# Another order of the first period on ScalarE and VectorE in a two-layer decoder kernel

**Profiler page.** The page is one execution under the profiler, slowest core; times in us unless marked ns, Lnnn a source line. Parts: engine busy times, 40 slices in busy tenths (PEclk is TensorE's granted clock), DMA queues, the critical chain, the costliest instruction groups (busy, mean ns, idle before and its releaser), DMA issues.

```text
span 684.9 us, 11182 instructions
## 1 busy us (share of the span) xinstructions
PE 536.6 (78%) x3380; PEld 392.9 (57%) x3380; DVE 404.1 (59%) x1300; ACT 284.1 (41%) x665; POOL 192.8 (28%) x187
## 2 busy tenths in 40 slices
PE   2598977657887998714888999898966799999970
PEld 1285663555655887613676667667643467666650
DVE  4457879798463433367648656959346455555545
ACT  2646665454241655421202246271720345555540
POOL 1102212725262555503122000214044032322330
PEclk9859999876888999956799599999986899999995
DMA  7910000404012222296000000000122111111107
GB/s 231 289 54 1 0 1 1 141 21 134 0 41 75 74 75 75 63 321 280 0 1 0 1 1 1 17 16 28 29 94 54 38 41 43 40 48 40 43 24 184
DMA packets 45053, 44.89 MB, mean 66 GB/s; under 512 B 8148, under 2 KB 40037, under 8 KB 44269
## 3 DMA queue, kind: packets, MB, share of 16 engines
q1 hardware_dynamic: 34917, 31.16, 15.4%
q0 software_dynamic: 4544, 9.35, 4.3%
q10 hardware_dynamic: 5536, 3.68, 1.9%
HBM read 31.79 MB, written 12.38 MB: 64 GB/s over the span
## 4 chain that ended last, share of the span: by engine, by line
PE 36%; DVE 13%; ACT 2%; issue 2%; DMA 2%; POOL 1%; SPq 0%; POOLq 0%; DVEq 0%; ACTq 0%
PE psum L1966 5%; PE psum L1980 5%; PE psum L1967 5%; PE psum L1793 3%; PE psum L1710 3%; PE psum L1973 3%; PE psum L1762 2%; DVE conv_idft L2154 2%; PE psum L1803 2%; DVE x L2428 1%; PE psum L1746 1%; PE psum L1832 1%; PE psum L1820 1%; DVE xat_rxT L2303 1%; PE psum L1720 1%
## 5 line engine op out<-in xcount | busy, mean ns | idle before, releaser
L2460 POOL DMA_INDIRECT slot_rows<-xat_xn_all,xat_slot_i x32 | 30.7, 961 | 130.8 <-DVE xat_slot_i L2224 122.2
L2466 POOL DMA_INDIRECT outputs<-xat_xn,kT x39 | 37.2, 954 | 97.2 <-DVE xat_xn L2418 97.2
L2039 ACT ACTIVATE arena<-psum 128x512 f32<-128x512 f32 x64 | 32.9, 611 | 58.8 <-PE psum L1793 58.6
L1411 POOL DMA_INDIRECT outputs<-first_o,arena x39 | 37.7, 967 | 40.0 <-DVE first_o L1336 40.0
L2407 DVE TENSOR_SCALAR arena<-psum 128x512 f32<-128x512 f32 x39 | 27.0, 692 | 30.5 <-PE psum L1966 30.5
L2116 ACT ACTIVATE arena<-arena 128x512 f32<-128x512 f32 x39 | 24.6, 630 | 45.3 <-DVE arena L2407 45.3
L2412 DVE TENSOR_TENSOR arena<-arena,psum 128x512 f32<-128x512 f32 x39 | 26.8, 687 | 27.3 <-ACT arena L2116 26.4
L1980 PE MATMUL psum<-ffn_down,arena 128*128 x312 | 41.4, 276 | 0.6 <-DVE xat_xn L2418 0.6
L2154 DVE TENSOR_REDUCE conv_idft<-psum 128x4 f32<-128x1024 f32 x32 | 37.4, 1209 | 7.5 <-PE psum L1762 7.1
L1966 PE MATMUL psum<-ffn_up,xat_qT 128*128 x78 | 40.9, 607 | 0.0
L1967 PE MATMUL psum<-ffn_up,xat_qT 128*128 x78 | 40.5, 601 | 0.0
(11 more groups left out here) (387 smaller groups left out, 1342.8 us busy)
## 6 DMA issues: line engine op xcount, KB each, us to landing
ffn_up<-in_ffn_up SPq DMA_DIRECT2D x1, 4096.0 KB, 16.0
arena<-slot_rows SPq DMA_DIRECT2D x39, 64.5 KB, 1.8
kT<-slot_rows SPq DMA_DIRECT2D x39, 64.5 KB, 1.8
kT<-in_ctx SPq DMA_DIRECT2D x1, 2048.0 KB, 9.1
arena<-in_ctxT SPq DMA_DIRECT2D x4, 512.0 KB, 6.4
arena<-outputs SPq DMA_DIRECT2D x8, 256.0 KB, 5.6
arena<-outputs ACTq DMA_DIRECT2D x8, 256.0 KB, 6.2
ffn_down<-in_ffn_down SPq DMA_DIRECT2D x1, 2048.0 KB, 19.7
```

The costliest lines, as they stand in the source:

```text
L1411: pool.indirect_dma_start(out=outputs_d, out_offset=bass.IndirectOffsetOnAxis(ap=row[:, n % ROW_LANES, D:D + 1].bitcast(U32), axis=0), in_ ...
L2039: act.activation(prob[:, s, hd, :, :], bank[RING[n % 4]].rearrange("p (a t) -> p a t", a=2), ACT.Exp, scale=XD ** -0.5).then_inc(probs_rea ...
L2466: pool.indirect_dma_start(out=outputs_d, out_offset=bass.IndirectOffsetOnAxis(ap=row[:, n % ROW_LANES, D:D + 1].bitcast(U32), axis=0), in_ ...
```

**Old kernel.**

- time, median of 3 runs: 689.45 us (688.2 to 691.14)
- the profiled execution: 686.76 us, span 684.9 us
- busy: PE, DVE, ACT, POOL: 78%, 59%, 41%, 28% of the span
- granted TensorE clock, 10 to 22 us: 1.00
- 22 to 29, 29 to 37, 37 to 47.5 us: 0.79, 0.71, 0.50
- 54 to 83 us: 1.00
- statistics of pairs 1 to 3 (VectorE): 14.91 to 20.74 us
- `find_crms` (VectorE): 53.29 to 58.01 us, one step of it 2.22 us
- the sixteen squares (ScalarE): 34.20 to 40.69 us

**Reference program.**

```python
# retention: x = x + attn(layernorm(x))
q, k = _apply_rotary(x @ Wq.T, x @ Wk.T)            # 4 heads of 32
v, g = x @ Wv.T, x @ Wg.T                           # 4 heads of 64
o = (q @ k.T * decay_mask) @ v                      # causal
x = x + (rmsnorm(o) * g_norm_w * silu(g)) @ Wo.T
# depool: x = x + xattn(layernorm(x), ctx)
def rmsnorm(x, g, eps=RMS_EPS):
    var = jnp.mean(jnp.square(x), axis=-1, keepdims=True)
    return x * jax.lax.rsqrt(var + eps) * g
h = jnp.einsum('bld,ed->ble', rmsnorm(embeds, g_res), W_in) + b_in
h_patch = rmsnorm(patch_embeds, g_init)             # the context; its squares are "csq", its 1/rms is "crms"
return _hnet_depool(h, h_patch, patch_lens)
# then a mixture of experts; the second layer has a long convolution,
# whose kernel is made of powers exp(rate * t):
powers = jnp.exp(logdA[:, :, None] * t)
k = jnp.einsum('dn,dnl->dl', C * dB, powers)
```

**Patch.** VectorE rotates pair 0 before it takes the statistics of the other pairs; `find_gains` goes from before the rotation to behind the masks of pair 0; `find_crms` goes from the end of period 0 to behind `dep_moments(0)` in period 1. ScalarE normalises pair 0 before it issues the second small transfer, copies v and gate ahead of the powers (with the Silu table loaded first, then Exp, then Silu again), normalises pair 1 behind the powers, and does the squares of the context in three groups (six, four, six). The scaling of `wo` moves behind the copies of v and gate of pair 1.

```diff
 # ScalarE
+            def find_squares(ts):
+                for t in ts:
+                    if t >= 2:
+                        act.wait_ge(csq_ready, t - 1)
+                    act.activation(csq[:, t % 2, :], cx[:, t, :], ACT.Square, accum_out=cms[:, t:t + 1]).then_inc(csq_ready, 1)
             act.wait_ge(ends_found, 1)
             act.dma_start(ends_d, end8[:, :]).then_inc(ends_stored, 16)
-            act.preload_act_table(ACT.Exp)
+            act.preload_act_table(ACT.Silu)
+            normalise(0)
             act.wait_ge(ends_stored, 16)
             act.dma_start(end_at[:, :, :], ends_d.rearrange("(o b) s -> o b s", o=1).to_broadcast([P, B, S])).then_inc(ends_spread, 16)
-            normalise(0)
             copy_xT(0)
+            copy_vg(0)
+            act.preload_act_table(ACT.Exp)
             core.wait_loaded(act, "kern")
             act.activation(rate[:, :], kw["alog"][:, :], ACT.Exp, scale=-1.0).then_inc(rates_ready, 1)
-            normalise(1)
             act.wait_ge(signed, 1)
             act.activation(late[:, :], rate[:, :], ACT.Exp, scale=float(P)).then_inc(rates_ready, 1)
             find_powers(0)
+            normalise(1)
             act.preload_act_table(ACT.Silu)
-            copy_vg(0)
-            core.wait_loaded(act, "ret")
-            for a in range(2):
-                act.activation(wo[:, a, :], wo[:, a, :], ACT.Copy, scale=gnorm[:, a:a + 1]).then_inc(wo_ready, 1)
             core.wait_loaded(act, "dep")
-            for t in range(NT):
-                if t >= 2:
-                    act.wait_ge(csq_ready, t - 1)
-                act.activation(csq[:, t % 2, :], cx[:, t, :], ACT.Square, accum_out=cms[:, t:t + 1]).then_inc(csq_ready, 1)
+            find_squares(range(6))
             for i in range(PAIRS):
 ...
                 if i < last:
                     copy_vg(i + 1)
+                if i == 0:
+                    core.wait_loaded(act, "ret")
+                    for a in range(2):
+                        act.activation(wo[:, a, :], wo[:, a, :], ACT.Copy, scale=gnorm[:, a:a + 1]).then_inc(wo_ready, 1)
+                    find_squares(range(6, 10))
                 if i + 2 < PAIRS:
                     normalise(i + 2)
                 copy_oT(i)
+                if i == 0:
+                    find_squares(range(10, NT))
 # VectorE
             pair_moments(core, vec, steps, part(0, PAIR), st, less, False, moments_ready)
+            core.wait_loaded(vec, "ret")
+            rotate(0)
             for q in range(1, PAIRS):
                 vec.wait_ge(x_loaded[q], 16)
             find_stats(range(PAIR, NT))
             pair_moments(core, vec, steps, slice(PAIR, NT), st, less, False, moments_ready)
-            find_gains()
-            core.wait_loaded(vec, "ret")
-            rotate(0)
             for i in range(PAIRS):
                 mask_scores(i)
                 if i == 0:
+                    find_gains()
                     core.wait_loaded(vec, "dep")
                     vec.tensor_copy(upto_sb[:, :], upto_s[:, :]).then_inc(set_up, 1)
                 else:
                     dep_moments(i - 1)
+                    if i == 1:
+                        find_crms()
                     mask_decays(i - 1)
 ...
                 find_ends(i)
                 scale_o(i)
-                if i == 0:
-                    find_crms()
```

**Predicted.** No single engine was taken to bound the kernel, but the chain of TensorE, ScalarE and VectorE handing on one pair's tiles. The late copy_xT(2) added 8 us to 689.45, giving 697.5 us, range 690 to 704.

**After the run.** Run time went up by 1.6%.

The changed kernel takes 697.14 us (median of 4 runs, 694.48 to 703.24) against 688.83 us (median of 4, 680.69 to 691.14): the ratio is 1.0165, 95% interval 1.0109 to 1.022. It is slower, by some 8 us where 8 were forecast. The profiled execution took 694.63 us, its span is 692.5 us against 684.9.

What follows compares the result with a forecast made beforehand.

Steps and rivals of the forecast that it cites:

- The new order gains 7.1 us at the first masks of VectorE: First period: VectorE rotates pair 0 during the projections, so its first masks start near 26.8 instead of 33.92 us.
- find_gains behind the masks and the squares on ScalarE eat most of it: First period: ScalarE waits to about 32.4 us; of 7.1 us gained, about 2.5 to 3.5 remain when oT(0) is copied.
- crms at 73.2, VectorE's scale_o(1) and the copy xT(2) near 82 us: Second period: crms follows dep_moments(0), so scale_o(1) starts near 82 instead of 77.34 us, copy_xT(2) near 82 instead of 73.68.
- add_dep(0), VectorE's addition of the first depooled pair to x, about 7.5 us late: Second period: TensorE's projections, v/gate products and make_dep follow the late copy_xT(2), so add_dep(0) comes about 7.5 us late.
- may also cost clock: Second period: TensorE's ten idle microseconds may also lower its clock; no size was given.
- No slack behind it gives this back: Behind add_dep(0): no slack was seen that recovers the delay, so 8 us were added to the total.
- The other way: Masks' whole 7.1 us survives to dep_moments(0): about 690 us; with make_o(0) also at full clock, about 685; faster 0.09.

**Why the prediction was right.**

The measured loss is 8.3 us by the medians (688.83 to 697.14 us, ratio 1.0165, interval 1.0109 to 1.022); 8 us were forecast. The cause is the one forecast: the reciprocal root of the context's mean squares, find_crms, now stands behind dep_moments(0) in period 1, while ScalarE, whose program is fixed, has scale_u(0), which needs that root, at the head of the same period. ScalarE waited 11.60 us for it and then did its powers, table load, squares and the copy xT(2), which the projections of pair 2 need, 9.1 us late (82.73 instead of 73.68 us). With find_crms moved ahead of add_y(0) and all else of the change kept, the kernel took 690.74 us, ratio 1.0026 (0.9983 to 1.007); with find_crms alone moved late in the kernel before, 703.54 us, ratio 1.017 (1.0084 to 1.0255). That settles the place of the root as the cause. That the number came out this close is in part luck: of the steps below, the last two of the sum missed in opposite directions.

Step by step:

- *The new order gains 7.1 us at the first masks of VectorE.* It gained 8.5 us (25.43 instead of 33.92 us). Right in kind, a little small.
- *find_gains behind the masks and the squares on ScalarE eat most of it; 2.5 to 3.5 us remain when oT(0) is copied.* 3.5 us remained (57.13 against 60.67 us). ScalarE waited 5.91 us for find_gains' product, and the copy xT(1) came at 41.95 us, where 43.8 was forecast. The output projection behind it then ran partly at half clock (3.29 instead of 2.05 us), so 2.3 us were left at add_y(0).
- *crms at 73.2, VectorE's scale_o(1) and the copy xT(2) near 82 us.* 74.3, 82.88 and 82.73 us. The sum had counted on 3 us gained before the root; 2.0 us were there. The durations of the kernel before carried over: powers 4.77 us, table load 1.28 us, scale_u 1.28 us.
- *add_dep(0), VectorE's addition of the first depooled pair to x, about 7.5 us late.* This step was mis-sized: 11.0 us (96.68 instead of 85.70 us). TensorE was busy 1.09 of the 10 us from 73 to 83 us, the granted clock was 0.50 there instead of 1.00, and the projections of pair 2 took 6.74 instead of 3.70 us. The forecast said that the idle time "may also cost clock" and put no number to it; the number is 3 us.
- *No slack behind it gives this back.* This step failed. 11.0 us late at add_dep(0), the kernel was 6.5 us late at the end of the tables, where the first layer's routing ends (210.40 against 203.92 us). About 1.1 us came back up to add_dep(1), the same addition for the next pair (134.19 against 124.28 us), and nothing from there to add_dep(2) (169.03 against 159.14 us), although the granted clock of 125 to 155 us was 0.88 and not 0.73. The largest part, 3.2 us, came back between the last two additions to x, 175.40 to 190.28 us in the changed kernel and 165.85 to 183.95 us before. That is the clock: from 176 to 184 us it was 0.57 before the change, from 185 to 191 us it was 1.00 in the changed kernel, and the same sixteen products of TensorE took 3.76 us before and 2.03 us after:

```profile
178.96 3.76 PE L755 MATMUL psum<-ret_rope,arena 128*128 128x128 f32 x16
```
```profile
187.25 2.03 PE L755 MATMUL psum<-ret_rope,arena 128*128 128x128 f32 x16
```

  The two misses have opposite signs and nearly cancel; the sum was better than its terms.
- *The other way: the masks' whole gain survives, and the products of make_o(0) run at full clock.* Neither happened: of 8.5 us at the masks 2.0 were left at the end of dep_moments(0), and the granted clock was 0.50 from 29 to 39 us, where these products ran.

What the forecast lacked is how the two parts of the late root go together. It counted the root's 2.6 us as delay of ScalarE alone. Put into the kernel with the early root, one at a time, each part makes a loss of about that size against the kernel before: ScalarE's wait alone (a semaphore, no work) 698.3 us, ratio 1.0137 (1.0099 to 1.0176); thirteen steps of the same size on VectorE alone, with nobody waiting for them, 695.93 us, ratio 1.0127 (1.0028 to 1.0227). Both together, as in the change, cost no more that can be measured: 1.0165 in one set of runs and 1.0132 (0.9988 to 1.0275) in another. They run side by side. In the changed kernel VectorE has done its root and then stands idle for 4.94 us until ScalarE's squares come; the longer delay hides the shorter. Taking away the longer one only uncovers the other: with scale_u(0) moved out of ScalarE's way and the root left late, the copy xT(2) came at 71.30 us, earlier than before the change, and then TensorE waited 3.79 us for VectorE's rotation, so that add_dep(0) was still 2.7 us later than before the change. What that is worth in time stays open: the ratio was 1.0116 (1.0034 to 1.0197), from four runs of which two (688.10 and 692.16 us) were within the spread of the kernel before and two (699.48 and 700.39 us) above it.

How the loss is shared between the two parts is not settled. Against the kernel with the early root, the wait alone brings 10.7 us and the spare steps alone 5.6 us at add_dep(0); at the end of the tables, against the kernel before, it is 5.1 and 4.6 us; the timed intervals overlap. The spare steps also took 3.8 us, where the root of the changed kernel took 2.7. Most of the difference goes by the clock: from 95 to 125 us it was 0.66 with the spare steps and 0.89 with the wait, and the stretch between the last two additions to x took 14.9 us with the wait alone, as in both traces of the changed kernel, and 18.2 us with the spare steps. Why the clock was higher there in these three traces, no run here shows: with the root alone moved late in the kernel before, ScalarE waited 12.41 us too, and the same stretch took 19.0 us.

The other half of the change, the new order of the first period, is worth nothing that can be measured once the root is early (1.0026, 0.9983 to 1.007): what the masks gained had come down to 1.1 us at add_dep(0), and the interval doesn't exclude a gain of that size. The end of the tables came at 205.37 against 203.92 us in the one trace of it, a run of 695.48 us that lost 2.7 us between add_dep(1) and add_dep(2), where every other trace took the same 34.8 to 34.9 us.

**What to carry to other kernels.**

Before a step is moved later, look up the first wait on its result on every other engine and what stands behind that wait in the engine's program: a 2.7 us step moved past a 4 us one made ScalarE stand for 11.6 us and TensorE idle, though TensorE uses scale_u's output only behind the v/gate products of the next pair (at 83.13 us in the kernel before, 19 us after scale_u started). And when a late step has both a consumer that waits and an engine that must do the work, cut both: the two delays run side by side, so that the one that is left can still cost as much as both (1.0137 and 1.0127 alone, 1.0132 to 1.0165 together). Last, a gain at the start of a chain counts at its end only: 8.5 us at the first masks were 3.5 us at the next hand-over and 2.0 us at the one after.

**What was unexpected of the hardware.**

With the late root left in place and ScalarE's scale_u(0) moved later, one step of the root took 1.28 instead of 0.17 us. VectorE's timeline:

```profile
73.30 0.17 DVE L113 SCALAR_TENSOR_TENSOR first_ctmp<-first_ctmp,first_cms 128x16 f32<-128x16 f32 x1
73.50 1.28 DVE L115 SCALAR_TENSOR_TENSOR first_crms<-first_ctmp,first_crms 128x16 f32<-128x16 f32 x1
```

and GpSimd's at that time:

```profile
73.50 1.26 POOL L1371 TENSOR_TENSOR x<-x,dep_bin 128x512 f32<-128x512 f32 x1 [21.25 <-ACT first_dxn L911]
```

The small step lasts just as long as GpSimd's addition. The thirteen spare steps on VectorE, added to the kernel with the early root, show the same (1.28 us at 75.03 us, GpSimd's addition 1.26 us at 75.02 us), and the kernel before had a root step of 2.22 us at 53.70 us while GpSimd's product of 2.34 us ran from 53.55 us. The Trainium skill, in "SBUF — State Buffer", section "Who interferes with whom", says that a DVE instruction with two SBUF inputs contends with a GpSimd instruction that reads SBUF, and that a copy, cast or tensor_scalar in a two-port mode does so too, the loser being blocked until the other is done. The traces agree: two of these stretched steps have two SBUF inputs, and the third is a tensor_scalar (that it ran in a two-port mode, no trace shows). A root of 2.7 us in the changed kernel became one of 3.8 us, in both runs, when it fell together with GpSimd's addition. In the changed kernel the addition came at 84.93 us and stretched a step of scale_o(1) instead (1.25 us at 84.97 us).

The clock, too, decided more than expected. In the changed kernel the granted clock was 1.00 from 66 to 72 us and 0.50 from 73 to 83 us, a stretch with TensorE busy for 1.09 us, and the projections that followed took 6.74 instead of 3.70 us; in the kernel before, with 8.51 us of that stretch busy, they ran at full clock. The Trainium skill, in "TensorE: Matmul & The Clock Gate", section "What's actually happening", describes a fall from 2.4 to 1.2 GHz after idle time; the trace agrees, by the numbers just given. Idle time is not the only case here: from 29 to 37 us of the changed kernel the clock was 0.50 as well, with TensorE busy for 8.00 of 8.00 us.
